# Late tiles of the shared expert in a pipeline across layer set-ups, in a four-layer gated mixture-of-experts kernel

### What is the reference?

```python
x = x + tanh(g_xattn[0]) * L0_xattn(layernorm(x), ctx, ctx, projection)       # random-feature attention
x = x + tanh(g_ffn[0])   * L0_ffn(layernorm(x), ...)    # shared silu expert + top 2 of 8
x = x + tanh(g_xattn[1]) * L1_xattn(layernorm(x), ctx, ctx, side, mask, ...)  # 16 heads
x = x + tanh(g_ffn[1])   * L1_ffn(layernorm(x), ...)    # top 2 of 8, no shared expert
x = x + tanh(g_xattn[2]) * L2_xattn(layernorm(x), ctx, ...)                   # similarity attention
x = x + tanh(g_ffn[2])   * L2_ffn(layernorm(x), ...)    # shared relu expert + top 2 of 8, biases
x = x + tanh(g_xattn[3]) * L3_xattn(layernorm(x), ctx, W, b)                  # linear + context mean
x = x + tanh(g_ffn[3])   * L3_ffn(layernorm(x), ...)    # shared gelu expert + top 2 of 8, biases
```

### Which lines change?

At the start, the loads of ctxT and projT are issued first, with a semaphore of their own that the first products wait for; ctxr has another, and the tanh of the gates moves behind the first exponential. The wait for the scaled keys moves from ahead of the first transpose into `attend`. In layer 1's set-up and in layer 3's, the three late tiles are interleaved: a tile's up product is issued ahead of the previous tile's down product, the first of them ahead of the last slot tile's. The last down products go among the first steps of the attention, and layer 1's key and value products use other PSUM banks. The wait for the experts' second biases (b2) moves from ahead of the slot loop to the first addition of a bias.

```diff
--- before.py
+++ after.py
@@ -197,6 +197,7 @@
 
         ps = [ctx.enter_context(nc.psum_tensor(f"ps{k}", [P, 512], F32)) for k in range(8)]
 
+        proj_in, ctxr_in = sem("proj_in"), sem("ctxr_in")
         x_in, ctx_in, w_shared, w_in = sems("x_in", NT // 4), sem("ctx_in"), sem("w_shared"), sem("w_in")
         xw_in, b1_in, b2_in, pad_in = sem("xw_in"), sem("b1_in"), sem("b2_in"), sem("pad_in")
         consts, tg_ready = sem("consts"), sem("tg_ready")
@@ -290,8 +291,10 @@
                 sp.dma_start(X[:, 4 * k:4 * k + 4, :],
                              src[4 * k * P:(4 * k + 4) * P, :].rearrange("(i p) d -> p i d", p=P)).then_inc(x_in[k], 16)
             x_rows(0, a["x"])
-            first = [(ctxT[:, :, :, :], a["ctxT"]), (ctxr[:, :, :, 0:D], a["ctxr"]), (projT[:, :, :], a["projT"]),
-                     (gateT[:, :, :, :], a["gateT"]), (small[:, 16:24], a["gates"].partition_broadcast(P)),
+            for dst, src in ((ctxT[:, :, :, :], a["ctxT"]), (projT[:, :, :], a["projT"])):
+                sp.dma_start(dst, src).then_inc(proj_in, 16)
+            sp.dma_start(ctxr[:, :, :, 0:D], a["ctxr"]).then_inc(ctxr_in, 16)
+            first = [(gateT[:, :, :, :], a["gateT"]), (small[:, 16:24], a["gates"].partition_broadcast(P)),
                      (bqk[:, :, :], a["bqk"]), (simw[:, :, :], a["simw"]), (bsim[:, :], a["bsim"].partition_broadcast(P)),
                      (rb3[:, :], a["rb3"].partition_broadcast(P))]
             for dst, src in first:
@@ -567,7 +570,7 @@
         @block.tensor
         def _(pe):
             pe.wait_ge(consts, 12)
-            pe.wait_ge(ctx_in, 16 * 9)
+            pe.wait_ge(proj_in, 16 * 2)
 
             def turn_pair(bank, src):
 
@@ -625,11 +628,6 @@
                                   start=(c == 0), stop=(c == nh - 1))
                 m.then_inc(d_done, 1)
 
-            def late(l, i):
-
-                up_product(l, i)
-                down_product(l, i)
-
             for l in range(LAYERS):
                 e0, n, ns = E0[l], NS[l] + SLOT_TILES, NS[l]
 
@@ -648,12 +646,12 @@
                                               start=(k == 0), stop=(k == DK - 1))
                     m.then_inc(set_pe, 1)
                     pe.wait_ge(set_act, 1)
+                    pe.wait_ge(ctxr_in, 16)
                     for b in range(B):
                         for s in range(2):
                             m = pe.matmul(ps[1 + b][0:M, 0:D + 1], rfk[:, s, b, :], ctxr[:, s, b, :],
                                           start=(s == 0), stop=(s == 1))
                     m.then_inc(set_pe, 1)
-                    pe.wait_ge(set_v, 1)
 
                     def turn_x(p):
                         pe.wait_ge(xn_ready, p + 1)
@@ -671,11 +669,15 @@
                     def attend(p):
                         pe.wait_ge(rf_ready, p + 1)
                         wait(pe, x_done, 2 * p)
+                        pe.wait_ge(set_v, 1)
                         for t in range(2):
                             m = pe.matmul(ps[2 + t][:, 0:D + 1], rf[:, p % 2, t * P:(t + 1) * P], KVZ[:, p // NPB, :],
                                           start=True, stop=True)
                         m.then_inc(o_done, 1)
                     for s in range(NP + 2):
+                        if s == 2:
+
+                            pe.wait_ge(ctx_in, 16 * 6)
                         if s < NP:
                             turn_x(s)
                         if 0 < s <= NP:
@@ -694,26 +696,27 @@
                     pe.wait_ge(xw_in, 16 * 6)
                     for c in range(DK):
                         for k in range(DK):
-                            m = pe.matmul(ps[c][:, 0:B * S2], qkvo[:, 1, k, c * P:(c + 1) * P],
+                            m = pe.matmul(ps[2 + c][:, 0:B * S2], qkvo[:, 1, k, c * P:(c + 1) * P],
                                           ctxT[:, k, :, :].rearrange("p b s -> p (b s)"),
                                           start=(k == 0), stop=(k == DK - 1))
                     m.then_inc(set_pe, 1)
+
+                    pe.wait_ge(y_ready, E0[1] - NL[0] - 1)
                     for b in range(B):
                         for k in range(DK):
-                            pe.matmul(ps[2 + b][:, 0:D], ctxT[:, k, b, 0:P], qkvo[:, 2, k, :],
+                            pe.matmul(ps[7 - b][:, 0:D], ctxT[:, k, b, 0:P], qkvo[:, 2, k, :],
                                       start=(k == 0), stop=(k == DK - 1))
                         wait(pe, last_keys, DK * B)
                         for k in range(DK):
-                            m = pe.matmul(ps[2 + b][0:4 * KR, D:2 * D], ctxR[:, k, b, :], qkvo[:, 2, k, :],
+                            m = pe.matmul(ps[7 - b][0:4 * KR, D:2 * D], ctxR[:, k, b, :], qkvo[:, 2, k, :],
                                           start=(k == 0), stop=(k == DK - 1))
                     m.then_inc(set_pe, 1)
 
                     pe.wait_ge(set_act, 2)
-                    late(0, E0[1] - 3)
+                    up_product(0, E0[1] - 2)
+                    down_product(0, E0[1] - 3)
                     pe.wait_ge(set_v, 5)
                     pe.wait_ge(vready, B)
-                    late(0, E0[1] - 2)
-                    late(0, E0[1] - 1)
 
                     def queries(i):
                         wait(pe, xT_ready, C0[1] + i + 1)
@@ -799,8 +802,12 @@
                                           start=(k == 0), stop=(k == DK - 1))
                         m.then_inc(o_done, 1)
                     turn_x(0)
+                    up_product(0, E0[1] - 1)
+                    down_product(0, E0[1] - 2)
+                    down_product(0, E0[1] - 1)
                     queries(0)
                     turn_x(1)
+                    pe.wait_ge(y_ready, E0[1])
                     scores(0, 0)
                     queries(1)
                     scores(0, 1)
@@ -965,15 +972,15 @@
                         if s >= 6:
                             router(2, s - 6)
                 if l == 3:
-                    late(2, ETILES[2] - 3)
+                    up_product(2, ETILES[2] - 2)
+                    down_product(2, ETILES[2] - 3)
                     pe.wait_ge(simset, 3)
                     for b in range(B):
                         for k in range(DK):
                             m = pe.matmul(ps[7][:, b * D:(b + 1) * D], csum[:, k, b:b + 1].to_broadcast([P, P]),
                                           W3x[:, 1, k, :], start=(k == 0), stop=(k == DK - 1))
                     m.then_inc(set_pe, 1)
-                    late(2, ETILES[2] - 2)
-                    late(2, ETILES[2] - 1)
+                    up_product(2, ETILES[2] - 1)
                     pe.wait_ge(simset, 4)
 
                     def turn_x(p):
@@ -992,6 +999,9 @@
                     for s in range(NP + 1):
                         if s < NP:
                             turn_x(s)
+                        if s < 2:
+
+                            down_product(2, ETILES[2] - 2 + s)
                         if s >= 4:
                             upward(s - 4)
                         if s < NP:
@@ -1042,7 +1052,8 @@
                 for i in range(NF[l], n):
                     if i == ns - 1:
                         pe.wait_ge(w_in, 16 * E * (l + 1))
-                    if i + 1 < n:
+                    if i + 1 < n or NL[l]:
+
                         upward(i + 1)
                     if SHARED[l] and i == NF[l] + (2 if l == 3 else 0):
                         counts()
@@ -1060,8 +1071,6 @@
 
         @block.scalar
         def _(act):
-            act.wait_ge(ctx_in, 16 * 9)
-            act.activation(tg[:, :], small[:, 16:24], ACT.Tanh).then_inc(tg_ready, 1)
             act.wait_ge(consts, 12)
 
             def turned_r(l, p):
@@ -1096,13 +1105,15 @@
                     m.then_inc(hT_ready, 1)
 
             for l in range(LAYERS):
+                if l and NL[l - 1]:
+                    hidden_rows(l - 1, ETILES[l - 1] - NL[l - 1])
                 if l == 1:
                     act.wait_ge(set_pe, 3)
                     for c in range(DK):
-                        m = act.activation(kT[:, c, :], ps[c][:, 0:B * S2], ACT.Identity, bias=bqk[:, 1, c:c + 1])
+                        m = act.activation(kT[:, c, :], ps[2 + c][:, 0:B * S2], ACT.Identity, bias=bqk[:, 1, c:c + 1])
                     m.then_inc(set_act, 1)
                 if l and NL[l - 1]:
-                    for i in range(ETILES[l - 1] - NL[l - 1], ETILES[l - 1]):
+                    for i in range(ETILES[l - 1] - NL[l - 1] + 1, ETILES[l - 1]):
                         hidden_rows(l - 1, i)
                 n = NS[l] + SLOT_TILES
 
@@ -1116,6 +1127,8 @@
                     act.activation(rfk[:, :, :, :].rearrange("p s b m -> p b s m"),
                                    ps[0][0:KH, 0:4 * M].rearrange("p (b s m) -> p b s m", b=B, s=2),
                                    ACT.Exp, scale=1.0 / 16.0).then_inc(set_act, 1)
+                    act.wait_ge(ctx_in, 16 * 6)
```

(30 more changed lines are left out.)

### What did one profiled run look like?

One profiled execution on the slowest core, in us unless ns is written; L12 is line 12 of the kernel. 1 busy time (PEld: TensorE's weight loads), 2 busy tenths in 40 slices (PEclk: granted clock), 3 DMA queues, 4 the chain that ended last, 5 costly groups with the idle time before them and its releaser, 6 DMA issues.

```text
span 1870.1 us, 31734 instructions
## 1 busy us (share of the span) xinstructions
PE 1712.8 (92%) x11266; PEld 1555.7 (83%) x11266; DVE 861.4 (46%) x1858; ACT 478.3 (26%) x1536; POOL 654.3 (35%) x650
## 2 busy tenths in 40 slices
PE   6999999999899999499997799988999998898994
PEld 4898999998677777399996688888999997788994
DVE  4343222223487776555543543442333332764453
ACT  2521111111464554011110221322323221232331
POOL 2001333333366654134463211012333331404662
PEclk9999999999999888599998898998999999999997
DMA  7052222224400000223234600331222227112446
GB/s 308 23 218 58 38 37 37 38 35 113 203 30 28 22 25 27 74 40 51 47 49 91 262 12 18 125 133 42 41 35 39 36 35 293 41 43 60 71 72 163
DMA packets 74085, 145.62 MB, mean 78 GB/s; under 512 B 9659, under 2 KB 62191, under 8 KB 69071
## 3 DMA queue, kind: packets, MB, share of 16 engines
q0 software_dynamic: 32144, 45.93, 14.3%
q1 hardware_dynamic: 41791, 97.67, 13.8%
HBM read 101.76 MB, written 41.81 MB: 77 GB/s over the span
## 4 chain that ended last, share of the span: by engine, by line
PE 86%; DVE 6%; issue 3%; ACT 2%; DMA 2%; SPq 1%; POOL 0%; DVEq 0%; POOLq 0%; ACTq 0%
PE ps L609 34%; PE ps L623 29%; PE ps L762 3%; PE ps L733 2%; PE ps L1027 2%; PE ps L748 2%; PE ps L1018 2%; PE ps L798 1%; PE ps L576 1%; PE ps L591 1%; DVE W L1398 1%; DVE X L1405 1%; ACT misc L1092 1%; PE ps L923 1%; PE ps L723 1%
## 5 line engine op out<-in xcount | busy, mean ns | idle before, releaser
L623 PE MATMUL ps<-W,misc 128*128 (+1 forms) x2200 | 510.0, 384 | 15.9 <-ACT misc L1092 10.6
L623 PEld LDWEIGHTS ps<-W,misc 128*128 128x128 f32 x2200 | 410.8, 193 | 68.9 <-ACT misc L1092 13.1
L546 POOL DMA_INDIRECT y_rows<-tiles,idx x127 | 208.8, 1644 | 474.5 <-DVE tiles L1751 464.4
L609 PEld LDWEIGHTS ps<-xT,X 128*128 128x128 f32 x2496 | 293.6, 194 | 18.6 <-issue 14.9
L609 PE MATMUL ps<-xT,X 128*128 128x128 f32 x2496 | 294.5, 277 | 13.7 <-issue 13.7
L1092 ACT ACTIVATE misc<-ps,b1T 128x128 f32<-128x128 f32 x660 | 182.0, 378 | 474.2 <-PE ps L609 474.1
L532 POOL DMA_INDIRECT tiles<-xn_rows,idx x137 | 138.8, 1013 | 274.4 <-DVEq L1720 194.8
L609 PEld LDWEIGHTS ps<-xT,W 128*128 128x128 f32 x1872 | 223.8, 194 | 7.8 <-issue 4.0
L609 PE MATMUL ps<-xT,W 128*128 128x128 f32 x1872 | 224.5, 278 | 3.3 <-issue 3.3
L1730 DVE COPY X<-W 128x2048 f32 x78 | 103.5, 1327 | 236.4 <-PE ps L609 229.5
L609 PE MATMUL ps<-arena,W 128*128 128x128 f32 x1280 | 155.2, 280 | 1.4 <-issue 1.4
(11 more groups left out here) (277 smaller groups left out, 1945.9 us busy)
## 6 DMA issues: line engine op xcount, KB each, us to landing
W<-in_w SPq DMA_DIRECT2D x18, 2048.0 KB, 17.4
W<-in_w SPq DMA_DIRECT2D x8, 1536.0 KB, 19.1
W<-in_w SPq DMA_DIRECT2D x9, 1024.0 KB, 17.8
y_rows<-X SPq DMA_DIRECT2D x64, 128.0 KB, 1.8
X<-y_rows SPq DMA_DIRECT2D x16, 512.0 KB, 6.7
xn_rows<-W SPq DMA_DIRECT2D x24, 256.0 KB, 2.1
tiles<-xn_rows,idx POOLq DMA_INDIRECT x137, 2.8
y_rows<-zb POOLq DMA_DIRECT2D x1, 2176.0 KB, 11.2
```

Of the source, the lines that this page charges most:

```text
L546: pool.indirect_dma_start(y_rows[0:ROWS_ALL, :], bass.IndirectOffsetOnAxis(ap=idx[:, j:j + 1].bitcast(U32), axis=0), ysl[u], None, compute ...
L609: m = pe.matmul(ps[2 * u + c // 4][:, c % 4 * P:(c % 4 + 1) * P], w1[l][j % 2][:, at:at + P] if is_slot(l, i) else W[:, E * WSIZE[l] + at: ...
L623: m = pe.matmul(ps[4 + 2 * bank_set(l, i)][:, 0:D], hT[l][:, i % 2, c * P:(c + 1) * P], W[:, bass.ds(e * WSIZE[l] + (DK * UP[l] + c * D), D)],
```

### How long did it take before?

| what | value |
| --- | --- |
| time, median of 3 | 1870.74 us (1867.61 to 1879.62) |
| profiled execution | 1871.94 us, span 1870.1 us |
| TensorE (PE) busy | 1712.8 us, 92% |
| VectorE (DVE) busy | 861.4 us, 46% |
| ScalarE (ACT) busy | 478.3 us, 26% |
| GpSimd (POOL) busy | 654.3 us, 35% |
| chain that ended last | PE 86%, DVE 6%, issue 3%, ACT 2%, DMA 2% |
| up products L609, down products L623 | 34% and 29% of the chain |
| granted clock, 1565.9 to 1571.2 us | 0.68 |
| granted clock, 1267.0 to 1273.8 us | 0.54 |

### Did it help?

The edit saved 1.6% of the run time.

| what | before | changed |
| --- | --- | --- |
| time, median | 1874.42 us (1867.61 to 1879.62, 4 runs) | 1841.05 us (1836.31 to 1856.12, 4 runs) |
| ratio | | 0.9839, 95% interval 0.9801 to 0.9877 |
| profiled execution | 1871.94 us, span 1870.1 | 1836.31 us, span 1834.4 |
| PE busy | 1712.8 us | 1698.5 us |

The kernel is faster by 1.6%, 30 us by the ratio. The spans of the two profiled executions lie 35.7 us apart. All ratios are worked out from the single executions and not from the medians; one execution each of the kernels with the start and with the biases' wait put back was slower as a whole, and their ratios leave it out while their medians hold it.

The account below looks back on a forecast made before the run. The prediction took TensorE, busy for 92% of the span, as the bound. Its terms, 5 + 10 + 4.5 + 11 = 30.5 us, take 1870.7 to 1840; delays at reloads make 1842 likeliest, range 1833 to 1856.

Parts of the forecast that it names:

- Layer 1's set-up: Layer 1's late tiles: interleaving covers three gaps such as 1.17 us, first scores begin about 1 us sooner; 4.5 us.
- The biases' load: Layer 2's first bias: moving the wait to the addition removes about 7 us idleness and 3 us slow clock; 10 us.
- The clock's term: Layer 2, the 32 products behind the bias wait: 6.75 us against 3.73 usually; 3 us of slow clock to come out.
- The start: Start: first products at about 6.5 instead of 10.85 us, pipeline begins near 13.5 instead of 18.50; 5 us less.
- Layer 3's set-up: Layer 3: three 2.26 us gaps go, down products mostly regain clock, two move into the pipeline; 11 us kept of 17.
- a later reload of the rows and a later first pair: Layer 3: extra up product delays the rows' reload by 3.6 us, two products delay the first pair by several more.
- The rival by which the kernel was to end slower: Two boundaries: scatters and reloads 3.6 us later and rearranged VectorE order stall pipelines, clock drops; costs 35 us, leaving 1875.

### Why was the prediction right, and where its steps were not?

The change made the kernel faster by 30 us (ratio 0.9839, interval 0.9801 to 0.9877), and 22 to 25 us of that come from four waits of TensorE that it took out of stretches where TensorE sets the pace. The largest is the wait for the biases' load, 8.3 us. The prediction said 1842 us and the median was 1841.05 us. That this is so close is in part luck: the prediction's parts were together 5 to 9 us too large, most of all layer 3's, and 5 to 8 us of the measured gain belong to no part that the runs show.

**Layer 1's set-up** was to give 4.5 us: three gaps of about 1.2 us, in which TensorE waited for the activation of a late tile, and an earlier start of the scores. It gave 4.29 us. With this part alone put back, the stretch from the first key product to the first scores was 34.07 us, as in the kernel before; with it in, 26.22 us, and 3.56 us for the product moved ahead. The mechanism was right, and so was the size, though a wait that the prediction did not name is in it: 0.91 us for VectorE's normalized rows ahead of the third late tile.

**The biases' load** was to give 10 us, 7 of idleness and 3 of slow clock. It gave 8.3 us between the first two profiles (27.3 us from the first to the third slot tile before, 19.0 after). With the wait alone put back, VectorE waited 6.89 us for the load, TensorE idled 9.53 us, and the stretch from the first to the third slot tile was 25.9 us instead of 19.0. The idleness was sized well. The clock's term was not: TensorE still idles 2.66 us there, and the 32 products behind it took 5.34 us in the changed kernel's first trace and 3.81 in its second, so 1.4 or 2.9 us came back rather than a sure 3.

**The start** was to give 5 us. The first transpose came 4.44 us sooner, with a table load of 1.28 us between the first products and the exponential, as the prediction allowed. The prediction took it that this carries over in full and left out that the start runs slow: in both kernels TensorE goes on at the lower of its two speeds for some 30 us, where four transposes take 1.09 to 1.12 us against 0.60 to 0.66 us later. The moment at which it gets faster varies between traces with the same instructions, so the second up product of six traces with the new start came anywhere from 44.1 to 50.0 us. In the first pair of profiles only 2.1 us were left there; over the six and two with the old start the means lie 4.0 us apart (47.6 and 51.6 us). So the part gave 2 to 4 us, and the runs do not say more closely how much carries over.

**Layer 3's set-up** was to give 11 us. The attention's first transpose of normalized rows did come 13.65 us sooner. But 7.3 us were left at the up product of layer 3's second shared tile, and with this part alone put back the stretch grew by only 6.9 us. The prediction took 6 us off for a later reload of the rows and a later first pair; the reload cost VectorE 1.52 us, and a further loss that the prediction did not see lay in a store. The attention of layer 3 now starts while nine loads of 1 MB for the experts are still under way on the queue of the SyncE engine (the DMA engines are busy throughout from 1535 to 1563 us), and the store of the normalized rows, issued behind them at 1551.67 us, lands 13.36 us later, where such a store has a median of 2.1 us. VectorE waits 6.16 us for that buffer, and TensorE's clock is granted at 0.50 between 1558 and 1570 us. With four of the eight expert loads issued behind the stores, that wait was gone and the stretch was 5.8 us shorter (324.3 us instead of 330.1), 13.1 us below the kernel before; the kernel took 1832.86 us. The clock had fallen before the wait, and it fell there without the wait too (four transposes in 1.06 us at 1559.21 us), but there it was back at 1561.87 us (0.64 us for four), and in the changed kernel only at 1576.12 us. The Trainium skill (DMA: Bandwidth & Descriptors, "Queues, rings and completion order") says that an engine's descriptors of one queue are consumed in the order of the ring; these two runs agree. They do not tell that order from a mere sharing of the DMA engines' time with the loads.

By the first pair of profiles the four parts come to 2.1 + 4.3 + 8.3 + 7.3 = 22.0 us, of 35.7 us between the spans. Nearly all of the rest is layer 1's attention, where the change does nothing: 308.3 us before and 294.9 us after, 13.4 us. In it a tile takes 15.4 us where the clock is granted in full and 17.1 us where it is granted at 0.90; before, eight tiles took 17.1 us, and after, none did and one took 19.2 us (granted at 0.73). Is this an effect of the change? Two kernels that share every instruction of the changed one up to layer 2's slot tiles, one with the biases' wait put back and one with layer 3's set-up put back, took 311.8 and 299.4 us for it, and with the start put back it took 312.4. So neither the changed set-up nor anything else in the change brings the fast attention for sure; it varied from 291 to 312 us in seven traces with at least three of the four parts in place. This variation is as wide as the 20 us by which the changed kernel's own runs differ (1836.31 to 1856.12 us); that it makes up most of them is likely and not shown, as only two of these runs have a trace.

What stays open: measured a second time, the changed kernel gave the ratio 0.9839 again, 30 us, with an interval from 22 to 38 us. The four parts give 22 to 25 us. Either the remaining 5 to 8 us are within the measurement, or the change makes the slow attention rarer. No run here tells these apart: by the ratios of the four kernels with one part put back, the parts would come to 28 us, but each ratio is uncertain by 6 us or more. The predicted sum of 30.5 us was right as a total; as a list of waits it was 5 to 9 us too large.

The rival by which the kernel was to end slower, later scatters and reloads that stall the new pipelines, was there only as a small wait: 1.52 us at the reload in layer 3.

### What carries over to other kernels?

Where a two-stage tile (product, activation, product) stands among other work, issue the next tile's first product ahead of this tile's second; the gap it covers can be read off the trace, and it came out within 0.2 us here (4.3 us for 4.5). Put a wait in front of the instruction that needs the data, not ahead of the loop. When work moves earlier, ask what transfers will then be in flight: here 6 us went back because a store was issued behind weight loads that nobody needed yet. And before a difference between two single profiles is put down to a change, cut both into stretches: 13.4 of 35.7 us lay in a stretch that other traces show to vary by itself.

### What did the runs show of the hardware?

At the start the windows' granted clock reads 1.00 (12 to 20 and 26 to 31 us, in all eight traces), though four transposes take 1.09 to 1.12 us there, which is what they take where the clock is granted at 0.50 in layer 3 (1.12 us at 1565.95). So at the start this column and the durations contradict each other, and this document goes by the durations. Busy DMA engines are not what makes the products slow there: with the biases' wait put back, four transposes took 0.63 us at 31.33 us, while the DMA share was still 1.02. This line is the window of the changed kernel in layer 3:

```profile
1558.00:1570.00 12.00, 8.10 (x28) 6.04 (x28) 5.02 (x18) 1.19 (x2) 3.87 (x8) 0.50 0.59 226
```

And this one is its window at the start:

```profile
12.00:20.00 8.00, 6.75 (x19) 3.38 (x19) 4.20 (x16) 1.47 (x3) 1.15 (x3) 1.00 1.07 429
```

The Trainium skill (TensorE: Matmul & The Clock Gate, "Seeing it yourself") warns that the trace's clock events have been seen to be unreliable; these rows agree.

The end of the slow phase at the start was not at a fixed point of the program either. With the same instructions up to there the first up product, at 32.96 to 36.29 us, took 3.84 us in one trace, all of it at full speed, and 6.40 us in another.

The same gap gave different clocks: three waits of 2.26 us in layer 3's old set-up made two of the down products behind them slow (5.41 and 5.33 us for 3.72) in the kernel before, and one of them (5.41 us) in the run with that set-up put back.
